# Linear attention with one column of ones per head, reciprocals per head, and the gate's two bias rows added once

## The chip, the cores and the metric

The kernel runs on one core of one Trainium2 chip. The metric is the time of one execution on the device in microseconds (us), the median of several runs. Lower is better. The core's engines are TensorE (PE in the profile, with its weight loads as PEld), VectorE (DVE), ScalarE (ACT), GpSimd (POOL) and SyncE (SP).

## What is computed

A residual stream x of 16 sequences of 64 tokens and 256 channels (1024 tokens) goes through two layers of attention and feed-forward blocks, all in float32. The change touches one block, the first self-attention, a linear attention with 16 heads of 16 channels. Cut to what matters:

```python
x = x + _L0_attn_ref(_layernorm(x, axis=-1), ...)

def _L0_attn_ref(x, Wh, bh, Wq, bq, Wk, bk, Wv, bv, beta, ln_w, ln_b, Wo, bo):
    h = x @ Wh + bh
    q = jax.nn.sigmoid(x @ Wq + bq).reshape(b, n, D, HEADS)
    k = jax.nn.sigmoid(x @ Wk + bk).reshape(b, n, D, HEADS)
    v = (x @ Wv + bv).reshape(b, n, D, HEADS)
    kv = jnp.einsum('bndh,bnmh->bdmh', k, v)
    num = jnp.einsum('bndh,bdmh->bnmh', q, kv)
    k_sum = jnp.einsum('bndh->bdh', k)
    den = jnp.einsum('bndh,bdh->bnh', q, k_sum)[:, :, None, :]
    attn = (num / den).reshape(b, n, HEADS * D)
    ln = layer norm of attn over its 256 channels, * ln_w + ln_b
    gated = ln * (h + beta)
    return jax.nn.relu(gated @ Wo + bo)
```

The denominator is one number per token and head. There is no mask over tokens, so the sums over n run over the 64 tokens of a sequence.

## The kernel before

The program is a row of stages, each one block of the model, one after the other: cross attention, this linear attention, a top-2 expert layer, a top-k cross attention with a filter and a feed-forward layer, a path attention, an expert-choice layer. A stage starts when every engine has left the one before. x stays in SBUF through all of them. The order of the work on each engine is the order of the code, and semaphores tie the engines together; nothing is reordered by a scheduler.

The stage is the function `linear_attention`. SyncE loads its weights and bias rows, eleven transfers, all counted on `w_loaded`; TensorE, ScalarE and VectorE each wait for all eleven. Meanwhile `LayerNorm` normalises x and turns it, so that channels lie on partitions. Channels are sorted by head beforehand: a head's 16 channels are neighbours, 8 heads make one half of 128 channels (`KD` = 2 halves).

The work is then done in four rounds (`PAIRS`), each for 256 tokens: two tiles u of 128 tokens, and in each tile two sequences b of 64 tokens. TensorE's order in a round is what matters:

- L833: q for 256 tokens (four matmuls), into bank 0.
- L840, L842: k and v of tile u side by side in bank 1 or 3, 512 columns; L842 adds the bias row by a matmul whose stationary operand is a row of ones (one partition deep). Ahead of each tile it waits for VectorE to have divided that tile's numerators of the round before.
- `finish_round` for the round before: wait for `gated`, four transposes (L817), wait for ScalarE to bring them to SBUF (L881), two times two matmuls with Wo (L823) and the bias row (L825).
- L847, L849, L850: h of tile u, then the bias row bh, then the row beta, both through the row of ones.
- L861: for each sequence b, k transposed times `v1`. `v1` holds per tile, half m and token 128 value columns followed by 128 columns of ones, so that one matmul of 256 columns gives k·v and, in its second 128 columns, the sum of k (repeated 128 times). The two sequences of a tile lie in rows 0 to 63 and 64 to 127 of TensorE's array.
- VectorE (L920) multiplies each of the four results, 512 elements a partition, with a mask of blocks that keeps only a head's own channels, and writes `kv` to SBUF.
- L868: q times `kv`, 256 columns for each half: 128 numerators and 128 denominators, the denominators equal within a head. It waits for VectorE's two masks of its tile.

Then VectorE's row of steps: per tile a reciprocal of all 2 x 128 denominators (L926), the multiplication with the numerators (L927) and the statistics (L928); then mean and variance (L931, L933), a square root on ScalarE (L896), and over both tiles the normalisation (L937), gain (L942), bias (L944) and the product with h (L948), which gives `gated`. After the last TensorE result of a round it adds the outcome to x (L909) and takes statistics of x (L912). ScalarE makes q and k (sigmoid), copies v into `v1` (L891), and brings the transposes (L881). GpSimd copies the next 256 tokens (L805).

The rounds overlap by a little: TensorE does q, k and v of round i + 1 while VectorE works on round i. After the fourth round nothing is left to overlap with.

In float32 each matmul of the program appears as two MATMUL records in the trace (and two weight loads), so "x16" of L861 is eight matmuls.

## Time and profile before

| | us |
|---|---|
| time of the kernel, median of 3 runs | 2489.64 (2487.96 to 2493.12) |
| the profiled execution | 2498.39 |
| its span in the trace | 2496.2 |
| the linear attention stage in it, first to last instruction | 856.8 to 985.7 |
| of it, four rounds and the finish | 864.6 to 985.7 |

The profile is one execution, with times in us from the start of the span. A busy share says how long an engine had an instruction in flight; for TensorE, whose matmuls are pipelined, the distance from one start to the next tells more than the length of one record. The granted clock of TensorE (PEclk) is a share of 2.4 GHz; it takes two levels, 1.00 (2.4 GHz) and 0.50 (1.2 GHz), so that a mean of 0.67 over a stretch means that a third of it ran at the full clock.

### The profile page before, as it was taken

The page shows a single profiled execution, that of the slowest core. Times are in us where ns is not written, and L with a number is a line of the kernel's source. Part 1 is how long each engine was busy: PE and PEld are TensorE (multiplying, and loading weights), DVE is VectorE, ACT ScalarE, POOL GpSimd, SP SyncE. Part 2 cuts the span into 40 slices and gives each one's busy share as a digit, 9 for nine tenths or more (in the row PEclk, how much of TensorE's full clock was granted, in tenths as well). Part 3 has the DMA queues.
Part 4 walks back from the last instruction along what each step waited for, and adds up shares of the span by engine and source line. Part 5 has one row for each costly group of instructions (what it writes and reads, how often), then busy time and mean ns, then how long its engine had stood idle before and what let it go on. Part 6 is the DMA issues. An engine that isn't in the chain of part 4 may idle for free. (4 is left out here: it accounts for less than half of the span.)

```text
span 2496.2 us, 61525 instructions
## 1 busy us (share of the span) xinstructions
PE 2224.3 (89%) x26428; PEld 1493.7 (60%) x26428; DVE 1420.9 (57%) x2527; ACT 980.6 (39%) x1545; POOL 576.9 (23%) x591
## 2 busy tenths in 40 slices
PE   7999999999999897998988888888898768989899
PEld 3555555555555554555555555555563468888787
DVE  4344433333333244445899999995946567776522
ACT  3444444444443421111655555553136224444321
POOL 1039700000000000000133232325304336565100
PEclk9999999999999886999999999998998879999899
DMA  3211111111110000111322222221001122222132
GB/s 95 55 28 29 28 30 53 28 28 28 55 29 2 27 0 13 32 38 41 95 83 81 74 81 78 80 81 40 1 1 36 26 44 47 36 48 28 69 124 95
DMA packets 137692, 117.91 MB, mean 47 GB/s; under 512 B 110438, under 2 KB 121978, under 8 KB 132731
## 3 DMA queue, kind: packets, MB, share of 16 engines
q1 hardware_dynamic: 133114, 114.23, 16.8%
q8 instruction: 192, 3.15, 0.5%
q10 hardware_dynamic: 4352, 0.26, 0.1%
q14 instruction: 34, 0.27, 0.0%
HBM read 107.11 MB, written 7.34 MB: 46 GB/s over the span
## 5 line engine op out<-in xcount | busy, mean ns | idle before, releaser
L676 DVE TENSOR_REDUCE xa_part_max<-psum 128x2 f32<-128x802 f32 (+1 forms) x256 | 241.9, 987 | 493.4 <-PE psum L423 493.3
L577 ACT ACTIVATE xa_probT<-psum,zero_column 128x1024 f32<-128x1024 f32 (+1 forms) x224 | 223.6, 1049 | 308.1 <-PE psum L441 308.0
L1396 POOL TENSOR_TENSOR tk_exp_all<-tk_exp_all,tk_exp_left 128x577 f32<-128x577 f32 x64 | 120.9, 1889 | 361.6 <-ACT tk_exp_left L1567 361.6
L1620 DVE MAX8 tk_top<-tk_left 128x8 f32<-128x1601 f32 x96 | 175.1, 1824 | 4.1
L1622 DVE MATCH_REPLACE8 tk_left<-tk_top,tk_left 128x1601 f32<-128x1601 f32 x96 | 173.9, 1811 | 0.0
L1486 PE MATMUL psum<-tk_ctx,tk_attnT 128*128 128x192 f32 (+1 forms) x832 | 145.9, 333 | 16.5 <-ACT tk_attnT L1573 15.7
L1466 PE MATMUL psum<-tk_ctxT,tk_qwt 97*128 97x512 f32 (+1 forms) x256 | 128.4, 585 | 34.7 <-ACT tk_ctxT L1529 34.7
L1486 PEld LDWEIGHTS psum<-tk_ctx,tk_attnT 128*128 128x128 f32 (+1 forms) x832 | 136.8, 192 | 23.8 <-ACT tk_attnT L1573 21.5
L434 PE MATMUL psum<-xa_qbd,xa_kT 32*128 32x128 f32 (+1 forms) x3328 | 124.0, 283 | 22.8 <-DVE xa_part_max L676 18.9
L464 PEld LDWEIGHTS psum<-xa_probT,xa_v 128*32 128x32 f32 x6656 | 98.8, 110 | 62.8 <-issue 62.2
L434 PEld LDWEIGHTS psum<-xa_qbd,xa_kT 32*128 32x128 f32 (+1 forms) x3328 | 103.8, 182 | 49.2 <-issue 28.3
L423 PE MATMUL psum<-xa_kT,xa_qbd 32*128 32x401 f32 (+1 forms) x1024 | 124.0, 549 | 8.8 <-DVE xa_part_max L676 4.9
L800 POOL MEMSET la_v<- 128x512 f32 x1 | 0.5, 526 | 559.0 <-remote 559.0
L1467 PE MATMUL psum<-tk_ctxT,tk_qwt 96*128 96x512 f32 (+1 forms) x256 | 126.7, 579 | 0.0
L1030 PE MATMUL psum<-m_ln_xnT,m_gate_up 128*128 128x512 f32 x272 | 122.1, 603 | 0.5 <-ACT m_scores L1051 0.5
L464 PE MATMUL psum<-xa_probT,xa_v 128*32 128x64 f32 x6656 | 116.9, 221 | 0.4 <-ACT xa_probT L577 0.4
L441 PE MATMUL psum<-xa_shift,xa_ones_of 32*128 32x512 f32 (+1 forms) x896 | 112.8, 562 | 0.0
L1466 PEld LDWEIGHTS psum<-tk_ctxT,tk_qwt 97*128 97x128 f32 x256 | 51.7, 213 | 94.4 <-issue 94.4
L406 PE MATMUL psum<-xa_wv,xa_ctx 128*128 128x256 f32 (+1 forms) x416 | 107.2, 396 | 0.8 <-ACT xa_kT L570 0.6
L395 PE MATMUL psum<-xa_ctx,xa_wk 128*128 128x401 f32 (+1 forms) x256 | 103.1, 525 | 0.3 <-ACT xa_kT L570 0.3
L406 PEld LDWEIGHTS psum<-xa_wv,xa_ctx 128*128 128x128 f32 (+1 forms) x416 | 72.4, 186 | 45.9 <-issue 24.1
L1030 PEld LDWEIGHTS psum<-m_ln_xnT,m_gate_up 128*128 128x128 f32 x272 | 52.5, 194 | 59.9 <-issue 58.5
(487 smaller groups left out, 4296.6 us busy)
## 6 DMA issues: line engine op xcount, KB each, us to landing
tk_ctx<-in_ctx SPq DMA_DIRECT2D x16, 1248.0 KB, 5.4
tk_ctxT<-in_ctxT SPq DMA_DIRECT2D x16, 1200.8 KB
ec_w<-in_ec_w SPq DMA_DIRECT2D x16, 1024.0 KB, 6.8
xa_ctx<-in_ctxT SPq DMA_DIRECT2D x16, 800.5 KB, 5.1
xa_ctx<-in_ctxT SPq DMA_DIRECT2D x32, 400.2 KB, 7.2
m_gate_up<-in_m_gate_up SPq DMA_DIRECT2D x17, 256.0 KB, 2.6
m_down<-in_m_down SPq DMA_DIRECT2D x17, 128.0 KB, 2.5
ff_w<-in_ff_w SPq DMA_DIRECT2D x2, 1024.0 KB, 5.6
```

Of the source, the lines that this page charges most:

```text
L406: mmul(out(k, side, at), ctx[:, h, 0, k * P:k * P + width(k)], wv[:, 0, :], start=(at == 0), stop=False, skip_group_check=True)
L423: mmul(ps[:, bank[j // 2] + j % 2, 0:z - a], qbd[rows, h, m].rearrange("p e t -> p (e t)"), kT[rows, h, m, a:z], start=True, stop=True).th ...
L434: mmul(ps[0:w, bank[j // 2] + j % 2, at:at + P], kT[rows, h, m, k * P:k * P + w], qbd[rows, h, m].rearrange("p e t -> p (e t)"), start=(k ...
L464: mm = mmul(ps[32 * j:32 * j + 32, 6 + h, slot * T:(slot + 1) * T], v1[0:w, k, 8 * m + 2 * j + e, :], probT[0:w, par, j // 2, j % 2, at:at ...
L577: a_.activation(probT[0:w, par, u, :, 0:n], ps[0:w, at:at + 2, 0:n], ACT.Exp, bias=core.zero[0:w, :]).then_inc(e_done, 1)
L676: v.tensor_reduce(part_max[:, n, m, 2 * u:2 * u + 2], ps[:, bank[u]:bank[u] + 2, 0:z - a], AX.X, ALU.max, negate=True).then_inc(max_step, 1)
L1030: mm = nc.tensor.matmul(ps[:, 2 * n + g, :], wgu[:, slot, k, g, :], ln.xnT[:, k, n * 512:(n + 1) * 512], start=(k == 0), stop=(k == KD - 1))
L1466: nc.tensor.matmul(flat[:, a:z], qwt[0:CH + 1, g, h, :], ctxT[0:CH + 1, h, 0, a:z], start=True, stop=False)
L1467: mm = nc.tensor.matmul(flat[:, a:z], qwt[0:CH, 2 + g, h, :], ctxT[0:CH, h, 1, a:z], start=False, stop=True)
L1486: mm = nc.tensor.matmul(flat[:, CCOL:CCOL + C], aT[0:width(c), c, :], ctx[0:width(c), h, c, :], start=(c == KC - 1), stop=(c == 7))
L1620: c.step(nc.vector.max(best, src))
L1622: c.step(nc.vector.match_replace(left[:, u % 2, :], best, src, TAKEN))
```

## The change

Three edits, all in `linear_attention`:

- `v1` has per half 8 heads of 17 columns, 16 values and a one, 136 columns (`WIDE`) in place of 256. GpSimd sets the whole of `v1` to one at the start, and ScalarE writes the values into 16 of each 17 columns. The products L861 and L868 (now L862 and L869) are 136 columns wide, the masked `kv` is 272 elements a partition in place of 512.
- The reciprocal is taken of 16 denominators a tile and token (2 halves of 8 heads) in place of 256, and broadcast over a head's 16 channels in the multiplication that follows.
- bh and beta are added once on VectorE, on one partition, before the rounds; the matmul that added beta in each tile is gone. TensorE waits for `blocks_made` to reach 2 before its first matmul of the rounds.

```diff
-        v1 = sb("v1", [P, 2, KD, 2, P])
-        kv = sb("kv", [P, 4, KD * 2 * P])
-        rden, attn = sb("rden", [P, 2, KD, P]), sb("attn", [P, 2, KD, P])
+        v1 = sb("v1", [P, 2, KD, WIDE])
+        kv = sb("kv", [P, 4, KD * WIDE])
+        rden, attn = sb("rden", [P, 2, KD, HEADS]), sb("attn", [P, 2, KD, P])
...
-            nc.gpsimd.memset(v1[:, :, :, 1, :], 1.0).then_inc(ones_made, 1)
+            nc.gpsimd.memset(v1[:], 1.0).then_inc(ones_made, 1)
...
             pe.wait_ge(ones_made, 1)
+            pe.wait_ge(blocks_made, 2)
...
-                    nc.tensor.matmul(ps[:, 2 + 2 * u, 0:D], core.ones[:], bh[:], start=False, stop=False)
-                    nc.tensor.matmul(ps[:, 2 + 2 * u, 0:D], core.ones[:], beta[:], start=False, stop=True).then_inc(h_ps, 1)
+                    nc.tensor.matmul(ps[:, 2 + 2 * u, 0:D], core.ones[:], bh[:], start=False, stop=True).then_inc(h_ps, 1)
...
-                            mm = nc.tensor.matmul(ps[:, BANK[2 * u + b], m * D:(m + 1) * D], k[rows, u, m * P:(m + 1) * P],
-                                                  v1[rows, u, m, :, :], start=True, stop=True)
+                            mm = nc.tensor.matmul(ps[:, BANK[2 * u + b], m * WIDE:(m + 1) * WIDE], k[rows, u, m * P:(m + 1) * P],
+                                                  v1[rows, u, m, :], start=True, stop=True)
...
-                    nc.scalar.activation(v1[:, u, :, 0, :], ps[:, 1 + 2 * u, D:2 * D].rearrange("p (a b) -> p a b", a=KD),
+                    nc.scalar.activation(v1[:, u].rearrange("p m (a c) -> p (m a) c", a=HEADS)[:, :, 0:HEAD],
+                                         ps[:, 1 + 2 * u, D:2 * D].rearrange("p (n c) -> p n c", c=HEAD),
                                          ACT.Copy).then_inc(v_sb, 1)
...
+            nc.vector.tensor_tensor(bh[:], bh[:], beta[:], ALU.add).then_inc(blocks_made, 1)
+            dve.wait_ge(blocks_made, 2)
+            mask = blocks[:].unsqueeze(1).unsqueeze(3).broadcast_to([P, KD, HEADS, HEAD + 1])
...
-                    c.link(nc.vector.reciprocal(rden[:, u, :, :], nd[:, :, 1, :]))
-                    c.link(nc.vector.tensor_tensor(attn[:, u, :, :], nd[:, :, 0, :], rden[:, u, :, :], ALU.mult))
+                    c.link(nc.vector.reciprocal(inverse, nd[:, :, HEAD]))
+                    c.link(nc.vector.tensor_tensor(attn[:, u].rearrange("p m (a c) -> p (m a) c", c=HEAD), nd[:, :, 0:HEAD],
+                                                   inverse.unsqueeze(2).broadcast_to([P, KD * HEADS, HEAD]), ALU.mult))
```

On TensorE, in the first round, this stood between v of the second tile and the end of the round (an output's shape stands at the end of a row, with the count of such instructions in a row; the loop over rounds 2 to 4 has the same, behind `finish_round`):

```order
L847 MATMUL psum<-la_wh,la_xt 128x256 x2
L849 MATMUL psum<-la_bh,ones_row 128x256
L850 MATMUL psum<-la_beta,ones_row 128x256
L847 MATMUL psum<-la_wh,la_xt 128x256 x2
L849 MATMUL psum<-la_bh,ones_row 128x256
L850 MATMUL psum<-la_beta,ones_row 128x256
L861 MATMUL psum<-la_v,la_k 128x256 x8
L868 MATMUL psum<-la_kv,la_qT 64x256 x8
```

And this stands there now:

```order
L849 MATMUL psum<-la_wh,la_xt 128x256 x2
L851 MATMUL psum<-la_bh,ones_row 128x256
L849 MATMUL psum<-la_wh,la_xt 128x256 x2
L851 MATMUL psum<-la_bh,ones_row 128x256
L862 MATMUL psum<-la_v,la_k 128x136 x8
L869 MATMUL psum<-la_kv,la_qT 64x136 x8
```

Nothing has moved; two matmuls a round are gone, and two kinds are narrower.

On VectorE, in the first round, this stood between the load of the weights and the end of the first tile's division:

```order
L903 TENSOR_REDUCE la_blocks<-ident 128x8
L920 TENSOR_TENSOR la_kv<-psum,la_blocks 128x512 x4
L926 RECIPROCAL la_rden<-psum 128x256
L927 TENSOR_TENSOR la_attn<-psum,la_rden 128x256
L928 BN_STATS la_stats<-la_attn 128x6
```

And this stands there now:

```order
L905 TENSOR_REDUCE la_blocks<-ident 128x8
L906 TENSOR_TENSOR la_bh<-la_bh,la_beta 1x256
L923 TENSOR_TENSOR la_kv<-psum,la_blocks 128x272 x4
L930 RECIPROCAL la_rden<-psum 128x16
L931 TENSOR_TENSOR la_attn<-psum,la_rden 128x256
L933 BN_STATS la_stats<-la_attn 128x6
```

One instruction is new, ahead of the rounds; in each round the same instructions stand in the same order, the masks and reciprocals with fewer elements.

## Rows read from the trace of the kernel before

**Rows 1.** The head of the page.

```profile
span 2496.2 us, 61525 instructions
```

**Rows 2.** Busy time by stretch: start:end, length, PE, PEld, DVE, ACT, POOL, PEclk, DMA.

```profile
864.60:884.00 19.40, 19.11 (x69) 11.14 (x69) 3.67 (x5) 4.90 (x8) 0.62 (x1) 0.83 0.00 0
884.00:905.80 21.80, 20.15 (x86) 11.11 (x84) 12.36 (x25) 5.69 (x10) 0.62 (x1) 1.00 0.00 1
905.80:936.60 30.80, 29.53 (x86) 16.43 (x84) 12.48 (x25) 5.61 (x10) 0.62 (x1) 0.67 0.00 0
967.40:976.00 8.60, 0.16 (x3) 0.04 (x1) 7.80 (x17) 0.29 (x1) 0.00 (x0) 0.65 0.00 1
```

**Rows 3.** Timeline of PE, first to third round: start, us, what, [idle before <-releaser].

```profile
878.00 3.66 PE L861 MATMUL psum<-la_v,la_k 64*128 64x256 f32 x16
...
900.58 0.59 PE L850 MATMUL psum<-la_beta,ones_row 1*128 1x256 f32 x2
901.10 2.10 PE L861 MATMUL psum<-la_v,la_k 64*128 64x256 f32 x16
903.61 2.29 PE L868 MATMUL psum<-la_kv,la_qT 128*64 128x256 f32 x16 [0.41 <-DVE la_kv L920]
905.83 1.99 PE L833 MATMUL psum<-la_xt,la_wq 128*128 128x256 f32 x8
...
912.43 1.12 PE L842 MATMUL psum<-la_bkv,ones_row 1*128 1x512 f32 x2
...
915.48 2.07 PE L823 MATMUL psum<-la_wo,la_gT 128*128 128x256 f32 x4 [0.69 <-ACT la_gT L881]
```

**Rows 4.** Timeline of PE, end of the third and of the fourth round, half clock.

```profile
929.79 3.95 PE L861 MATMUL psum<-la_v,la_k 64*128 64x256 f32 x16
...
936.63 1.99 PE L833 MATMUL psum<-la_xt,la_wq 128*128 128x256 f32 x8
...
959.73 1.06 PE L850 MATMUL psum<-la_beta,ones_row 1*128 1x256 f32 x2
960.72 3.95 PE L861 MATMUL psum<-la_v,la_k 64*128 64x256 f32 x16
```

**Rows 5.** Timeline of ACT, around the transposes of the fourth round.

```profile
944.81 0.41 ACT L891 ACTIVATE la_v<-psum 128x256 f32<-128x256 f32 x1
945.75 0.60 ACT L881 ACTIVATE la_gT<-psum 128x512 f32<-128x512 f32 x1 [0.53 <-PE psum L817]
```

**Rows 6.** DVE by form: busy us, mean ns | idle before, releaser.

```profile
L926 DVE RECIPROCAL la_rden<-psum 128x256 f32<-128x256 f32 x8 | 14.0, 1748 | 1.6 <-PE psum L868 1.6
L920 DVE TENSOR_TENSOR la_kv<-psum,la_blocks 128x512 f32<-128x512 f32 x16 | 10.2, 686 | 36.8 <-PE psum L861 36.7
L927 DVE TENSOR_TENSOR la_attn<-psum,la_rden 128x256 f32<-128x256 f32 x8 | 3.4, 425 | 0.3
L935 DVE RECIPROCAL la_std<-la_std 128x2 f32<-128x2 f32 x4 | 0.7, 166 | 1.4 <-ACT la_std L896 1.4
L903 DVE TENSOR_REDUCE la_blocks<-ident 128x8 f32<-128x128 f32 x1 | 0.3, 288 | 2.7 <-DMA la_bias<-in_la_bias 2.7
...
L1088 DVE TENSOR_TENSOR m_route<-m_part 128x128 f32<-128x128 f32 x1 | 0.4, 391 | 0.0
```

**Rows 7.** Timeline of DVE after the fourth round's products.

```profile
966.63 1.76 DVE L926 RECIPROCAL la_rden<-psum 128x256 f32<-128x256 f32 x1 [0.81 <-PE psum L868]
...
971.46 0.43 DVE L928 BATCH_NORM_STATS2 la_stats<-la_attn 128x6 f32<-128x256 f32 x1
...
975.16 0.75 DVE L948 TENSOR_TENSOR la_attn<-la_attn,psum 128x256 f32<-128x256 f32 x2
```

**Rows 8.** Timelines: weight loads at full clock, narrow matmuls at half clock.

```profile
883.98 1.38 PEld L833 LDWEIGHTS psum<-la_xt,la_wq 128*128 128x128 f32 x7 [0.38 <-issue]
...
991.68 6.84 PE L1019 MATMUL psum<-m_router,m_ln_xnT 128*128 128x16 f32 x32
```

**Rows 9.** Timeline: the first matmul of the rounds.

```profile
864.62 0.77 PE L833 MATMUL psum<-la_xt,la_wq 128*128 128x256 f32 x1 [1.45 <-POOL la_xt L805]
```

More of the change, by code:

```diff
@@ L759, in linear_attention @@
     nc, ins, ps = core.nc, core.ins, core.psum
-    PAIRS = TILES // 2
+    PAIRS, HEAD = TILES // 2, 16
+    HEADS, WIDE = P // HEAD, P + P // HEAD
     with ExitStack() as stack:
@@ L867, in _ @@
                         for m in range(KD):
-                            mm = nc.tensor.matmul(ps[T * b:T * b + T, 1 + 2 * u, m * D:(m + 1) * D],
+                            mm = nc.tensor.matmul(ps[T * b:T * b + T, 1 + 2 * u, m * WIDE:(m + 1) * WIDE],
                                                   qT[:, m, u * P + T * b:u * P + T * b + T],
-                                                  kv[:, 2 * u + b, m * D:(m + 1) * D], start=True, stop=True)
+                                                  kv[:, 2 * u + b, m * WIDE:(m + 1) * WIDE], start=True, stop=True)
                     mm.then_inc(nd_ps, 1)
@@ L903, in _ @@
             nc.vector.reduce_sum(blocks[:], core.ident[:].rearrange("p (a c) -> p a c", c=16), AX.X).then_inc(blocks_made, 1)
-            dve.wait_ge(blocks_made, 1)
-            mask = blocks[:].unsqueeze(1).unsqueeze(3).broadcast_to([P, 4, P // 16, 16])
+            nc.vector.tensor_tensor(bh[:], bh[:], beta[:], ALU.add).then_inc(blocks_made, 1)
+            dve.wait_ge(blocks_made, 2)
+            mask = blocks[:].unsqueeze(1).unsqueeze(3).broadcast_to([P, KD, HEADS, HEAD + 1])
             def add(i):
@@ L919, in _ @@
                     dve.wait_ge(ktv_ps, 4 * i + n + 1)
-                    nc.vector.tensor_tensor(kv[:, n, :].rearrange("p (m a c) -> p m a c", m=4, c=16),
-                                            ps[:, bank, :].rearrange("p (m a c) -> p m a c", m=4, c=16), mask,
+                    nc.vector.tensor_tensor(kv[:, n, :].rearrange("p (m a c) -> p m a c", m=KD, c=HEAD + 1),
+                                            ps[:, bank, 0:KD * WIDE].rearrange("p (m a c) -> p m a c", m=KD, c=HEAD + 1), mask,
                                             ALU.mult).then_inc(ktv_sb, 1)
                 for u in range(2):
-                    nd = ps[:, 1 + 2 * u, :].rearrange("p (m w n) -> p m w n", m=KD, w=2)
+                    nd = ps[:, 1 + 2 * u, 0:KD * WIDE].rearrange("p (n c) -> p n c", c=HEAD + 1)
+                    inverse = rden[:, u].rearrange("p m a -> p (m a)")
                     dve.wait_ge(nd_ps, 2 * i + u + 1)
-                    c.link(nc.vector.reciprocal(rden[:, u, :, :], nd[:, :, 1, :]))
-                    c.link(nc.vector.tensor_tensor(attn[:, u, :, :], nd[:, :, 0, :], rden[:, u, :, :], ALU.mult))
+                    c.link(nc.vector.reciprocal(inverse, nd[:, :, HEAD]))
+                    c.link(nc.vector.tensor_tensor(attn[:, u].rearrange("p m (a c) -> p (m a) c", c=HEAD), nd[:, :, 0:HEAD],
+                                                   inverse.unsqueeze(2).broadcast_to([P, KD * HEADS, HEAD]), ALU.mult))
                     c.step(nc.vector.bn_stats(stats[:, u, :], attn[:, u, :, :].rearrange("p a b -> p (a b)")))
```

## The prediction

> **What bounds the kernel now.** The stages run one after the other, so only the linear attention stage can change: 121 us from its first q matmul to its end, of a span of 2496.2 us [rows 1]. I read the busy time by stretch first. In rounds one to three TensorE is busy for 19.1 of 19.4, 20.2 of 21.8 and 29.5 of 30.8 us, VectorE for 3.7, 12.4 and 12.5 [rows 2]. TensorE sets the time of the rounds; the fourth reads like the third. After the fourth this turns round: for 8.6 us TensorE has 0.16 us of work and VectorE 7.8 [rows 2]. So what leaves TensorE counts in every round, what leaves VectorE counts in two places only: where TensorE waits for the masks (0.41 us ahead of L868 [rows 3]) and in the tail after the fourth round.
>
> The second thing to see is the clock. Rounds two and three hold the same instructions and take 21.8 us at a granted clock of 1.00 and 30.8 at 0.67 [rows 2]. The clock fell from 2.4 to 1.2 GHz behind the transposes of the third round's finish (L823 takes 2.07 us there [rows 3]), where TensorE had just done a bias matmul of one row, waited, turned four blocks, and waited again for ScalarE. It rose again near the end of the products L861 and L868, while L833 at 936.63 already runs in 1.99 us [rows 4]. The fourth round repeats this. Time saved on TensorE therefore has two prices.
>
> **The beta matmuls (L850).** From start to the next start one takes 0.52 us at the full clock (900.58 to 901.10 [rows 3]) and 0.99 at the half (959.73 to 960.72 [rows 4]). There are eight, all on TensorE's unbroken row of work: four in rounds one and two at full clock, four in the others at half. 4 x 0.52 + 4 x 0.99 = 6.0 us.
>
> **The stretch L861 to the next L833.** L861 takes 2.10 us at full clock and 3.95 at half [rows 3, 4]. What halving the clock added, 1.85 us, is the part that scales with columns; 0.25 us is fixed. At 136 of 256 columns 1.85 becomes 0.98, so L861 takes 1.2 us at full and 2.2 at half. L868 has as many records and columns and gains alike.
>
> At full clock the stretch is 4.73 us (901.10 to 905.83 [rows 3]): the first tile's products (1.15 with the hand-over), four masks in a row (2.5) and the second tile's L868 (1.0). A mask takes 686 ns for 512 elements, and a multiplication of 256 takes 425 [rows 6], so 1.02 ns an element and 441 ns for 272; four in a row about 1.55 us. New: 0.7 + 1.55 + 0.65, say 3.0. At half clock it is 6.84 us (929.79 to 936.63 [rows 4]), all of L861, two masks and a tile of L868. New: 2.2 + 0.9 + 1.2 = 4.3 us.
>
> Round one took 5.98 us (878.00 to 883.98 [rows 3, 8]) at a mixed clock; between 3.0 and 4.3 I take 3.9, as L861 took 3.66 us there, near the half clock's 3.95: 2.1 saved. Round two: 1.7. Round three: 2.5, of which I give back 0.9, since the clock was back only by 936.63, 6.8 us after L861 began; if it comes back at the same distance, the stretch of 4.3 us is over before, and up to 2.5 us of work behind it run at half, which cost up to 1.25. That leaves 1.6. Together 5.4 us.
>
> Two bounds on this. A matmul cannot follow faster than its weights are loaded. L1019 has only 16 columns, and its 32 records, each with a load of 128 columns, take 6.84 us at half clock, 0.21 each [rows 8]. The new pair of records needs 3.7 / 8 x 136 / 256 = 0.25 us at half clock, just above, so the gain stays; if the two halves of the array were loaded one after the other, a pair would need 0.43 and nothing would be gained there (a rival below).
>
> TensorE's weight loads bear on the same point. In L833, 128 rows deep, seven loads take 1.38 us, 0.20 each, while eight matmuls with 256 columns take 1.99, 0.25 each [rows 3, 8]: load and stream lie side by side. The Trainium skill (TensorE: Matmul & The Clock Gate, Part 3, The mechanism) says that a load overlaps running matmuls only where the row groups differ. By that rule L833 and L868, which use all rows, would pay load and stream in turn, 0.4 us for a record of L833. The trace doesn't agree here, and I go by the trace.
>
> **The reciprocals (L926).** 1748 ns for 256 elements and 166 for 2 [rows 6] make 6.23 ns an element, 253 ns for 16; 1.5 us less a tile, 3.0 a round. In rounds one to three TensorE works beside them, and only the wait for `gated` ahead of the transposes goes. What is late next is ScalarE: its copy of v ended at 945.22 and the copy of the transposes began at 945.75 [rows 5]. That one can now begin 0.53 us earlier and no more. Over three rounds that is at most 1.6 us; I take 1.4.
>
> **The tail.** From L861 of the fourth round (960.72 [rows 4]) to the end of L948 (975.91 [rows 7]) 15.2 us pass. New: L861 2.2, masks of the second tile to 3.1, its L868 to 4.3; the first tile's reciprocal, multiplication and statistics end at 4.4, beside that. Then the second tile's 0.28 + 0.46 + 0.43 give 5.6, and the rest, 4.0 us from the end of its statistics (971.89 to 975.91 [rows 7]), is unchanged: 9.6. Saved: 5.6 us.
>
> **The start.** TensorE began at 864.62, after VectorE's reduction of 0.29 us had waited for the last transfer [rows 6, 9]. The sum of the two rows comes behind it. No row adds 256 elements on one partition; between 166 ns (2 elements) and 425 (256 on all partitions) [rows 6] I take 425. TensorE waits for it, with all of round one behind: 0.3 us lost. GpSimd's memset of 544 in place of 512 elements is done long before.
>
> **Strided accesses.** The copy of v now writes, and the division reads, 16 of each 17 elements. L1088, which writes elements far apart, takes 391 ns for 128 [rows 6] where 1.02 ns an element gives 294: at worst 0.8 ns an element, 0.2 us for 256. That would take back 0.2 to 0.4 in each of three rounds (ScalarE) and 0.4 in the tail, 1.5 us in all. Runs of 16 are nearer to contiguous: I take nothing, and keep 1.5 for the range. The Trainium skill (SBUF — State Buffer, Door 1: The DMA port swizzle) says that a line has 16 bytes and each access that crosses to a new one pays; by it a run of 16 floats off its line touches 5 lines in place of 4, a quarter more. No run yet shows that here.
>
> **The sum.** 6.0 + 5.4 + 1.4 + 5.6 - 0.3 = 18.1 us with the clock falling where it fell. But the clock is part of it. The new rounds cost about 21.8 - 3.1 = 18.7 us at full and 30.8 - 4.1 = 26.7 with the fall, so each fall that doesn't happen gives 8. The fall followed a stretch poor in work between L842 and L823, which gets 0.5 us shorter, and fell in two of three loop rounds. The runs shown lie 5 us apart, so the pattern is not the same each time, and a median stands near a mean over patterns. I count a quarter of a fall: 2 us. Saved: 20 us. The profiled execution took 2498.39 us around its span of 2496.2, 8.75 above the median; its stage may have been one of the dearer ones, but the rest of the program is not touched. From the median, 2489.6 - 20 = 2469.5 us; its profile would read 2478.
>
> **The rivals.**
> *The clock stays up.* Without the beta rows and with shorter waits it falls in no loop round. The second round shows that this can be (clock 1.00 over 21.8 us [rows 2]). Two falls less: 18.1 + 16 = 34 us saved, 2456. Against it: the waits for ScalarE and the row of bias before them stay.
>
> *The narrow products are not faster,* for the loads or for a fixed price. Then L850, the masks (0.5 to 0.7 in each of three rounds), the 1.4 and, in the tail, 3.0 + 0.9 remain: 6.0 + 1.8 + 1.4 + 3.9 - 0.3 = 12.8 saved, 2477. For it: half of a product's length is not columns once it is short. Against it: L861 followed the clock by 1.85 of 2.10 us.
>
> *The clock doesn't come back, slower than before.* Place: the dense row L861, L868, at whose end the clock rose in rounds three and four. It shrinks from 6.8 to 4.3 us and now has a wait inside. If it no longer brings the clock back, L833 to L842, 7.7 us at full clock (905.83 to 913.55 [rows 3]), takes 14.6 in rounds two to four and about 14.6 in the first. Round one would be 24.9, rounds two to four 32.9 each with 5.3 for the tail and 9.7 for the finish: 138.6 against 121, so 2507. It decides from about three of the four rounds: one costs 7 beyond the forecast's 26.7 rounds, and 20 are to be lost. Against it: L833 and L840 follow at once and are as dense.
>
> **How the numbers follow.** Forecast, with one fall more or less: 0.70, 2461 to 2477 with its own bounds. Clock up: 0.14. No narrower products, or the strided loss on top: 0.11, to 2479. Clock lost: 0.03, and 0.02 for an outcome within 0.2%, between the last two. About 0.2% (5 us) is what a measurement of this kernel can tell from no change. The range 2459 to 2479 leaves out most of the clock-up case and the lost clock. Faster 0.95, same 0.02, slower 0.03.
>
> **What would show it.** L850 gone; L862 at 1.2 us (full) or 2.2 (half) for x16; L923 at 441 ns, L930 at 253; L931 near 425 and the copy of v at 0.39 to 0.41 us. The wait of L819 for L953 gone from the loop rounds, and L882 right behind the copy of v. From L862 of the fourth round to the end of L953 9.6 us. First q matmul 0.3 us later. Rounds of 18.7 us at clock 1.00 and about 27 where it fell. I would be wrong if the rounds shrank by less than 3 us at equal clock, or if a mean clock in rounds two to four differed from 0.67 to 1.00.

## The result and the profile after

| | us | runs |
|---|---|---|
| before, on the same chip | 2491.38 (2487.05 to 2499.01) | 6 |
| after | 2474.43 (2463.38 to 2478.57) | 6 |
| ratio after / before | 0.9922, 95% interval 0.9899 to 0.9944 | |
| the profiled execution, before and after | 2498.39 and 2477.20 | |

The change makes the kernel 0.78% faster: 17.0 us between the medians, 19.4 us by the ratio. The forecast was 2469.5 us, 20 saved. In a later section one of five runs, the profiled one of the changed kernel in two stages (974.56 us), is over 1.5% longer than the fastest of its kernel and counts as slow, so that what it enters stands there with it and without it.

The head of the page, after [rows 1]:

```profile
span 2475.5 us, 61494 instructions
```

The span fell by 20.7 us. Where they come from is read by stretch (start:end, length, then busy time of PE, PEld, DVE, ACT, POOL, the granted clock, DMA). The first three lines are rounds one to three, then comes the fourth up to its products; the last line is a stage far behind the change, the path attention.

```profile
864.10:881.00 16.90, 16.52 (x64) 8.98 (x64) 1.99 (x6) 4.90 (x8) 0.62 (x1) 0.82 0.00 0
881.00:906.60 25.60, 24.86 (x82) 13.91 (x80) 8.84 (x26) 5.69 (x10) 0.62 (x1) 0.69 0.00 1
906.60:925.80 19.20, 18.14 (x82) 10.08 (x80) 8.32 (x24) 5.69 (x10) 0.62 (x1) 0.97 0.00 0
925.80:941.60 15.80, 15.06 (x51) 7.76 (x49) 6.49 (x19) 5.68 (x10) 0.00 (x0) 1.00 0.00 0
...
1852.10:2322.10 470.00, 397.61 (x8984) 339.22 (x8984) 319.21 (x682) 193.14 (x419) 228.03 (x219) 0.88 0.21 35
```

The same stretch of the kernel before:

```profile
1880.30:2345.20 464.90, 393.83 (x8985) 335.36 (x8985) 317.71 (x682) 193.01 (x419) 228.01 (x219) 0.89 0.21 36
```

Against [rows 2], round by round: 19.4 to 16.9, 21.8 to 25.6, 30.8 to 19.2, the fourth up to its products 24.1 to 15.8 (from 936.63 to 960.72 in [rows 4]), the tail 15.2 to 8.6 (941.60 to 950.24). From the first q matmul to the last addition to x the stage took 120.3 us and takes 95.1, 25.2 less. Round two became longer, though it holds less: the clock fell in it (0.69) and had not before (1.00). In rounds three and four it is the other way round. So lines can be compared at equal clock only: a loop round without a fall takes 18.7 us (19.2 less what is left of the fall in it; 18.7 in a further profile below), with a fall 25.6.

Some 4.6 us of the 25.2 came back in later stages, which hold the same instructions: 5.1 more in the path attention (the two lines above), 2.3 more in the expert-choice layer, and 2.8 less in the expert layer. VectorE, ScalarE and GpSimd are as busy there as before, within 1.5 us in the path attention; the path attention has 115 us at the half clock in place of 103.

TensorE, rounds one to four (start, us, what, idle time before and its releaser):

```profile
864.06 3.75 PE L835 MATMUL psum<-la_xt,la_wq 128*128 128x256 f32 x8 [1.79 <-DVE la_bh L906]
...
878.03 1.30 PE L862 MATMUL psum<-la_v,la_k 64*128 64x136 f32 x16
...
881.03 1.99 PE L835 MATMUL psum<-la_xt,la_wq 128*128 128x256 f32 x8
...
887.63 1.12 PE L844 MATMUL psum<-la_bkv,ones_row 1*128 1x512 f32 x2
888.68 0.66 PE L819 MATMUL psum<-ident,la_attn 128*128 128x128 f32 x4
890.08 1.65 PE L825 MATMUL psum<-la_wo,la_gT 128*128 128x256 f32 x4 [0.74 <-ACT la_gT L882]
...
895.96 2.08 PE L849 MATMUL psum<-la_wh,la_xt 128*128 128x256 f32 x4
...
902.26 2.35 PE L862 MATMUL psum<-la_v,la_k 64*128 64x136 f32 x16
...
906.60 2.48 PE L835 MATMUL psum<-la_xt,la_wq 128*128 128x256 f32 x8
...
919.51 1.13 PE L849 MATMUL psum<-la_wh,la_xt 128*128 128x256 f32 x4
...
922.88 1.30 PE L862 MATMUL psum<-la_v,la_k 64*128 64x136 f32 x16
...
941.60 1.30 PE L862 MATMUL psum<-la_v,la_k 64*128 64x136 f32 x16
```

L850 is gone. L862 takes 1.30 us at the full clock and 2.35 at the half, where L861 took 2.10 and 3.95. The distance to the next q is 3.00 in round one and 4.34 in round two. L819 follows L844 at once; its wait for VectorE is gone. L825 still waits, 0.74 us, for ScalarE, and falls to the half clock in round two (1.65 us).

h of two tiles goes from L849 to L862, at the half clock from 895.96 and at the full from 919.51. In the kernel before it began here:

```profile
896.87 1.13 PE L847 MATMUL psum<-la_wh,la_xt 128*128 128x256 f32 x4
...
921.78 2.08 PE L847 MATMUL psum<-la_wh,la_xt 128*128 128x256 f32 x4
```

Up to L861 (901.10 and 929.79 [rows 3, 4]) it took 4.23 us at the full clock and 8.01 at the half; now it takes 3.37 and 6.30.

VectorE by form (line, form, count | busy us, mean ns | idle before, releaser), which answers to [rows 6]:

```profile
L923 DVE TENSOR_TENSOR la_kv<-psum,la_blocks 128x272 f32<-128x272 f32 x16 | 6.0, 434 | 25.5 <-PE psum L862 25.3
L931 DVE TENSOR_TENSOR la_attn<-psum,la_rden 128x256 f32<-128x256 f32 x8 | 3.4, 425 | 0.3
L930 DVE RECIPROCAL la_rden<-psum 128x16 f32<-128x16 f32 x8 | 2.0, 250 | 0.8 <-PE psum L869 0.5
L906 DVE TENSOR_TENSOR la_bh<-la_bh,la_beta 1x256 f32<-1x256 f32 x1 | 0.8, 779 | 0.0
```

Timeline: the start on VectorE and GpSimd, and ScalarE around the transposes of the third round.

```profile
862.86 0.29 DVE L905 TENSOR_REDUCE la_blocks<-ident 128x8 f32<-128x128 f32 x1 [2.39 <-DMA la_bias<-in_la_bias]
862.96 0.61 POOL L806 COPY la_xt<-la_ln_xnT 128x512 f32<-128x512 f32 x1 [6.16 <-ACT la_ln_xnT L201]
863.07 0.78 DVE L906 TENSOR_TENSOR la_bh<-la_bh,la_beta 1x256 f32<-1x256 f32 x1
...
915.23 0.38 ACT L892 ACTIVATE la_v<-psum 128x256 f32<-128x256 f32 x1
915.49 0.60 ACT L882 ACTIVATE la_gT<-psum 128x512 f32<-128x512 f32 x1
```

The addition took 779 ns, not 425, and TensorE starts behind it. ScalarE brings the transposes right behind its copy of v; it is what TensorE now waits for.

### The profile page after: what moved, and what is told of

It is laid out like the page before. It is cut to its first block and busy times, and to the rows that moved or that the text cites. A ratio compares the mean times of both kernels' runs of the same rounds, so it can differ in the third digit from the quotient of the medians.

```text
span 2475.5 us, 61494 instructions
## 1 busy us (share of the span) xinstructions
PE 2206.0 (89%) x26412; PEld 1484.4 (60%) x26412; DVE 1407.0 (57%) x2528; ACT 981.1 (40%) x1545; POOL 577.1 (23%) x591
## 5 line engine op out<-in xcount | busy, mean ns | idle before, releaser
L434 PE MATMUL psum<-xa_qbd,xa_kT 32*128 32x128 f32 (+1 forms) x3328 | 123.6, 282 | 22.1 <-DVE xa_part_max L676 18.9
```

The source lines that it names most:

```text
L434: mmul(ps[0:w, bank[j // 2] + j % 2, at:at + P], kT[rows, h, m, k * P:k * P + w], qbd[rows, h, m].rearrange("p e t -> p (e t)"), start=(k ...
```

## The experiments

Four explanations stood against each other; the expectations call them theories A to D. A is the forecast's own: each edit has its direct price at a given clock, and the prices add. B: the divisions carry nearly the whole gain. C and D say that what decides is how often the clock falls. By C the rows of bias bring the fall. By D the waits around the transposes do: the wait for VectorE, and behind it that for ScalarE. "Divisions" stands for the edit that takes fewer reciprocals.

### One part of the change alone, and the change again

The beta rows alone, put into the kernel before:

```diff
+            pe.wait_ge(blocks_made, 2)
...
-                    nc.tensor.matmul(ps[:, 2 + 2 * u, 0:D], core.ones[:], bh[:], start=False, stop=False)
-                    nc.tensor.matmul(ps[:, 2 + 2 * u, 0:D], core.ones[:], beta[:], start=False, stop=True).then_inc(h_ps, 1)
+                    nc.tensor.matmul(ps[:, 2 + 2 * u, 0:D], core.ones[:], bh[:], start=False, stop=True).then_inc(h_ps, 1)
...
+            nc.vector.tensor_tensor(bh[:], bh[:], beta[:], ALU.add).then_inc(blocks_made, 1)
```

> The kernel before with one edit: bh and beta added once on VectorE, the beta matmuls gone, TensorE waiting for the sum at the start. Theory A (TensorE's row of work): eight matmuls at 0.52 us (full clock) or 0.99 (half) leave, 4.2 to 7.9 us, less about 0.6 us at the start (the addition took 779 ns in the changed kernel's trace): 4 to 7 us faster. Theory B (the division on VectorE carries the gain): within 1 us of before. Theory C (the rows of bias are what lets the clock fall, so their going keeps it up): 12 us or more faster, with fewer falls in rounds two to four than two.

The columns and divisions without the beta part, in the kernel after:

```diff
-            pe.wait_ge(blocks_made, 2)
...
-                    nc.tensor.matmul(ps[:, 2 + 2 * u, 0:D], core.ones[:], bh[:], start=False, stop=True).then_inc(h_ps, 1)
+                    nc.tensor.matmul(ps[:, 2 + 2 * u, 0:D], core.ones[:], bh[:], start=False, stop=False)
+                    nc.tensor.matmul(ps[:, 2 + 2 * u, 0:D], core.ones[:], beta[:], start=False, stop=True).then_inc(h_ps, 1)
...
-            nc.vector.tensor_tensor(bh[:], bh[:], beta[:], ALU.add).then_inc(blocks_made, 1)
```

> The changed kernel with the beta matmuls and the two bias rows as before: only the narrow products, masks and reciprocals. Theory A: 18 to 20 us less what the first run gives, 12 to 14 us faster; a product L862 (x16) at 1.3 us full clock and 2.35 half as in the changed kernel, the distance from its first matmul in the fourth round to the end of the product with h about 9 us. Theory B (division): the same, since both edits are in it. Theory C (bias rows and the clock): under 10 us.

The divisions alone, in the kernel before (the columns stay 256, all ones are still multiplied):

```diff
-                    nd = ps[:, 1 + 2 * u, :].rearrange("p (m w n) -> p m w n", m=KD, w=2)
+                    nd = ps[:, 1 + 2 * u, :].rearrange("p (m w a c) -> p m w a c", m=KD, w=2, c=16)
...
-                    c.link(nc.vector.reciprocal(rden[:, u, :, :], nd[:, :, 1, :]))
+                    c.link(nc.vector.reciprocal(rden[:, u, :, :], nd[:, :, 1, :, 0]))
```

> The kernel before with one edit: the reciprocal taken of one of the 16 equal denominators of each head, 16 a tile in place of 256, broadcast in the multiplication; products and masks stay 256 and 512 wide. Theory A: 3.0 us in the tail after the fourth round and up to 1.4 us ahead of the transposes, 4 to 4.5 us faster. Theory B (the division carries the gain): 12 us or more faster.

The changed kernel once more, without an edit:

> The changed kernel once more, for a second profile and more times: is the pattern of the clock a matter of the run? Theory A: 15 to 21 us faster than before; rounds two to four 18.7 us each where the clock stays at 1.00 and 25 to 27 where it falls, with another pattern than in the first profile (there it fell in round two alone). Rival: the pattern belongs to the program, and it falls in round two alone again.

Measured, against the kernel before on the same chip (2487.27 us):

| | median us | ratio, 95% interval | by the ratio | by the forecast's terms |
|---|---|---|---|---|
| beta rows alone | 2489.96 | 0.9988 (0.9965 to 1.001) | -3 | -5.7 |
| columns and divisions | 2481.85 | 0.9957 (0.9936 to 0.9978) | -11 | -12.4 |
| divisions alone | 2475.55 | 0.9934 (0.9906 to 0.9961) | -16 | -4.4 |
| the change again | 2475.26 | 0.993 (0.9902 to 0.9958) | -17 | -18.1 |

The divisions alone bring as much as the whole change. The forecast's terms don't allow that: 4.4 us lies outside the interval, 10 to 23 us. B had said so, without a reason why. The interval of the beta rows, 9 us less to 2 more, holds both nothing and the forecast's 5.7, and excludes C's 12. Columns and divisions read 11 us, between A's 12 to 14 and C's under 10. The other two edits together add nothing on top of the divisions that these runs can tell. The changed kernel's second profile had no fall in its loop rounds and a stage of 86.7 us against 95.1, so the pattern belongs to the run and not to the kernel:

```profile
883.60:902.40 18.80, 17.75 (x83) 9.77 (x81) 8.57 (x25) 5.68 (x10) 0.61 (x1) 1.00 0.00 1
902.40:921.10 18.70, 17.65 (x83) 9.71 (x81) 8.52 (x25) 5.68 (x10) 0.62 (x1) 1.00 0.00 0
...
1850.30:2315.40 465.10, 393.24 (x8984) 334.90 (x8984) 317.17 (x682) 192.99 (x419) 227.72 (x219) 0.89 0.21 36
```

Its path attention took 465.1 us, as before the change. So the 5 us given back there in the first profile are not a property of the changed kernel either.

### The same in a program of two stages

In the full program the runs of one kernel lie far apart: 13.5 us for the changed one (8 runs), 27 for the one before (2483.09 to 2510.21, 27 runs). The next kernels leave out the last four stages, so that only the cross attention and the linear attention are left; their times are compared with each other alone. The first four of them (before, after, divisions alone, gap filled) ran on one chip, the other three on a second one. There the full kernel before took 2487.54 us, against 2491.31 on the first, 0.15% less, which is about 1.5 us (an estimate) of these 983; a difference across the two chips is no surer than that. The edit stands on top of each kernel:

```diff
-STAGES = tuple(range(6))
+STAGES = (0, 1)
```

First the two kernels themselves, and the divisions alone (five runs each, medians below).

> The kernel before cut to its first two stages, cross attention and linear attention; the four later stages are left out, so that the clock's pattern in them no longer adds to the spread. About 985 us, the yardstick of the next three runs. Both theories: a spread of 10 us or more, since the stage holds two or three falls of the clock at 7 to 9 us each, and their number differs by run.

> The changed kernel cut to its first two stages. Theory A (the sum of the prediction, 18 us plus a part of a fall): 18 to 22 us less than the cut kernel before. Rival (the full kernels' ratios, by which the whole change is worth no more than the reciprocals alone): about 12 us less.

> The kernel before with the reciprocals per head alone, cut to its first two stages. Theory A, direct price only: 4.4 us less than the cut kernel before (3.0 in the tail, 1.4 ahead of the transposes). Theory D (the wait for VectorE ahead of the transposes also decides whether the clock falls there, and the wait is gone): 10 to 15 us less, and in its trace no fall in rounds two to four at the transposes or one at most.

Before 983.29 us, after 965.94, the divisions alone 972.55. The whole change saves 17.4 us without the later stages, between A's 18 to 22 and the rival's 12. The divisions alone save 10.7, where their terms are 4.4; the other two edits together add 6.6, where their terms are 13.7. Without the changed kernel's longest run its median is 963.2, the whole change saves 20.1 and the other two edits 9.3.

The stretches say why. Rounds two, three and four (to its products) of the kernel before, in two stages:

```profile
884.90:906.90 22.00, 20.14 (x86) 11.09 (x84) 12.56 (x25) 5.57 (x10) 0.61 (x1) 1.00 0.00 0
906.90:936.50 29.60, 28.16 (x86) 15.40 (x84) 12.61 (x25) 5.64 (x10) 0.61 (x1) 0.71 0.00 0
936.50:953.70 17.20, 16.05 (x56) 8.54 (x54) 8.89 (x20) 5.68 (x10) 0.00 (x0) 1.00 0.00 0
```

Rounds two and three with the divisions alone:

```profile
883.80:905.20 21.40, 20.15 (x86) 11.13 (x84) 9.62 (x25) 5.68 (x10) 0.62 (x1) 1.00 0.00 1
905.20:926.60 21.40, 20.15 (x87) 11.14 (x85) 9.63 (x25) 5.68 (x10) 0.62 (x1) 1.00 0.00 0
```

TensorE has the same 20.15 us of work in a round. What went is the wait for VectorE ahead of the transposes, and in this profile no loop round has a fall any more. The length of that wait alone doesn't say in which round the clock falls: in the kernel before it was 0.66 us in round two, without a fall, and 0.56 in round three, where the clock fell.

```profile
893.25 0.66 PE L817 MATMUL psum<-ident,la_attn 128*128 128x128 f32 x4 [0.66 <-DVE la_attn L948]
894.59 1.13 PE L823 MATMUL psum<-la_wo,la_gT 128*128 128x256 f32 x4 [0.69 <-ACT la_gT L881]
...
915.21 0.66 PE L817 MATMUL psum<-ident,la_attn 128*128 128x128 f32 x4 [0.56 <-DVE la_attn L948]
916.55 1.55 PE L823 MATMUL psum<-la_wo,la_gT 128*128 128x256 f32 x4 [0.69 <-ACT la_gT L881]
```

### The wait put back, and the wait for ScalarE filled

If the waits around the transposes matter beyond their length, VectorE made late again must cost more than the lateness, and work put in ScalarE's gap must give more than it fills. First the changed kernel with an idle reciprocal of 240 elements ahead of each division; it makes VectorE about as late as it was before, or a little later (1.65 + 0.25 us against 1.75):

```diff
+                    nc.vector.reciprocal(idle[:, 0:D - HEADS * KD], gain[:, 0:D - HEADS * KD])
                     c.link(nc.vector.reciprocal(inverse, nd[:, :, HEAD]))
```

> The changed kernel, cut to its first two stages, with VectorE made late again: ahead of each reciprocal one more reciprocal of 240 elements that nobody reads, about 1.65 us, so that the product with h comes as late as in the kernel before. Direct price: 3.3 us in the tail and the wait ahead of the transposes back, under 1 us in each of three rounds: 4 to 6 us more than the cut changed kernel, 970 to 972. Theory D (waits at that place make the clock fall more often): 8 us or more, 974 and above.

Then the changed kernel in which TensorE does h of the next first tile between the transposes and the wait for ScalarE, and in which VectorE adds the bias rows behind GpSimd's copy, with TensorE waiting for them only ahead of h:

```diff
-            pe.wait_ge(blocks_made, 2)
...
                 mm.then_inc(turned, 1)
+                if between:
+                    between()
                 pe.wait_ge(gT_ready, i + 1)
...
-                    finish_round(i - 1)
-                for u in range(2):
+                    finish_round(i - 1, lambda: gate(0))
+                if first:
+                    pe.wait_ge(blocks_made, 2)
+                for u in ((0, 1) if first else (1,)):
...
+            dve.wait_ge(xt_ready, 1)
             nc.vector.tensor_tensor(bh[:], bh[:], beta[:], ALU.add).then_inc(blocks_made, 1)
```

> The changed kernel with two more edits, cut to its first two stages: h of the first tile is computed between the transposes and the product with Wo, so that TensorE has work while ScalarE copies; and TensorE waits for the sum of bh and beta only ahead of its first use, while VectorE adds behind GpSimd's first copy. Theory D: 0.9 us of waiting less in each of three rounds, 0.8 at the start, and no fall of the clock in the loop rounds: 4 to 10 us less than the cut changed kernel, with a spread under 5 us. Theory A alone: 3 to 4 us less, spread unchanged. The addition: 425 ns if the 779 came from GpSimd's copy beside it, 779 again if they are the price of a single partition.

With VectorE late: 979.79 us, 13.9 more than the changed kernel (16.6 without that kernel's longest run; on the second chip). Its timeline has the idle reciprocal and the wait that came back:

```profile
880.18 1.65 DVE L931 RECIPROCAL la_idle<-la_gain 128x240 f32<-128x240 f32 x1
...
889.54 0.66 PE L820 MATMUL psum<-ident,la_attn 128*128 128x128 f32 x4 [1.06 <-DVE la_attn L955]
```

Directly it costs 1.0 us in each of three rounds (19.7 at clock 1.00 against 18.7) and 3.0 in the tail (from L863 at 950.25 to L820 at 963.12, 12.87 us at the half clock, against 9.85 from L862 to L819 in the changed kernel in two stages): 6 in all. The rest is put down to the clock, which fell in two of three rounds of its profile:

```profile
880.80:900.50 19.70, 17.64 (x82) 9.61 (x80) 11.42 (x27) 5.58 (x10) 0.62 (x1) 1.00 0.00 1
900.50:927.30 26.80, 25.06 (x82) 13.91 (x80) 11.42 (x27) 5.58 (x10) 0.62 (x1) 0.68 0.00 0
927.30:950.30 23.00, 21.24 (x52) 10.53 (x50) 9.68 (x22) 5.58 (x10) 0.00 (x0) 0.71 0.00 0
```

That profile alone shows nothing: the changed kernel's own in two stages, its longest run, has two falls as well, in rounds two and four:

```profile
890.72 1.63 PE L825 MATMUL psum<-la_wo,la_gT 128*128 128x256 f32 x4 [0.74 <-ACT la_gT L882]
...
935.49 2.01 PE L825 MATMUL psum<-la_wo,la_gT 128*128 128x256 f32 x4 [0.74 <-ACT la_gT L882]
```

The clocks of all five runs say more; they stand at the end of the next part.

With the gap filled: 954.93 us, 11.0 less than the changed kernel (D had 4 to 10) and 28.4 less than the one before. Its five runs lie 1.6 us apart (954.7 to 956.25), those of the changed kernel 15 (959.81 to 974.56). Without that kernel's longest run the gain is 8.3 us and the spread 7.6. No loop round has a fall:

```profile
880.20:897.90 17.70, 17.39 (x82) 9.70 (x80) 8.49 (x25) 5.69 (x10) 0.62 (x1) 1.00 0.00 1
897.90:915.70 17.80, 17.49 (x83) 9.75 (x81) 8.61 (x25) 5.69 (x10) 0.62 (x1) 1.00 0.00 0
```

Its timeline, the start and the second round's transposes; L816 is h, L832 the product with Wo:

```profile
863.75 0.61 POOL L806 COPY la_xt<-la_ln_xnT 128x512 f32<-128x512 f32 x1 [6.16 <-ACT la_ln_xnT L201]
864.40 0.41 DVE L913 TENSOR_TENSOR la_bh<-la_bh,la_beta 1x256 f32<-1x256 f32 x1 [0.29 <-POOL la_xt L806]
864.51 3.69 PE L842 MATMUL psum<-la_xt,la_wq 128*128 128x256 f32 x8 [1.45 <-POOL la_xt L806]
...
887.89 0.66 PE L824 MATMUL psum<-ident,la_attn 128*128 128x128 f32 x4
888.38 1.03 PE L816 MATMUL psum<-la_wh,la_xt 128*128 128x256 f32 x4
889.34 0.69 PE L818 MATMUL psum<-la_bh,ones_row 1*128 1x256 f32 x2
889.97 1.13 PE L832 MATMUL psum<-la_wo,la_gT 128*128 128x256 f32 x4
```

L832 waits for nothing. A round is 1.0 us shorter at equal clock, three of them 3 us; the other 8 of the 11 (5 of the 8.3) are put down to the falls that don't happen, but for a few tenths at the start.

### The other two edits in two stages

The edits of the beta rows alone, and of columns and divisions without the beta part, as above, with two stages:

> The kernel before with the beta matmuls alone gone, cut to its first two stages. Theory A: 4 to 7 us less than the cut kernel before (983.3), so 976 to 979. Rival (the full kernel with this edit was not faster beyond its interval): within 2 us of it.

> The changed kernel with the beta matmuls as before, cut to its first two stages: narrow products, masks and reciprocals. Theory A: 12 to 14 us less than the cut kernel before, 969 to 971. Rival from the full kernels (10.7 us by the reciprocals alone, 5 to 10 by all three): no more than the reciprocals alone, 972 to 974, because the beta rows let the clock fall behind h as they did in the second profile.

The beta rows alone: 986.35 us, 3.1 more than before, where A had 976 to 979. That is across the two chips, and the full program had read 3 less by its ratio; so they save less than their 5.7, and a loss is not sure. A round with the fall got shorter (28.3 and 28.8 us, against 30.8 in [rows 2]), but the clock fell in two rounds and not in one. All five runs lie within 2.8 us, and the full program's profile of this edit had the same pattern:

```profile
885.20:913.50 28.30, 27.07 (x82) 14.68 (x80) 12.29 (x25) 5.65 (x10) 0.61 (x1) 0.70 0.00 1
913.50:942.30 28.80, 26.96 (x83) 14.50 (x81) 12.98 (x25) 5.57 (x10) 0.61 (x1) 0.70 0.00 0
```

So fewer rows of bias behind h don't keep the clock up; the row ahead of the transposes (L842) stands in every kernel here, also in the one without a fall. Columns and divisions without the beta part: 970.91 us, 12.4 less than before, as the forecast's terms have it, with two falls in its profile. The edits don't add: the columns give 1.7 us beyond the divisions, where their terms are 8.0, and the beta rows on top of both give 5.0 (7.7 without the longest run), where alone they gave nothing. Falls per loop (rounds two to four) in the profiles of all kernels:

| | wait for VectorE, us | wait for ScalarE, us | falls |
|---|---|---|---|
| before, full and two stages | 0.45 to 0.69, 0.46 to 0.66 | 0.69 | 2 and 1 |
| beta rows alone, full and two stages | 0.43 to 0.90, 0.44 to 0.87 | 0.69 | 2 and 2 |
| divisions alone, full and two stages | none | 0.74 | 0 and 0 |
| columns and divisions, full and two stages | none | 0.74 | 1 and 2 |
| after, twice full and two stages | none | 0.74 | 1, 0 and 2 |
| after with VectorE late | 1.05 to 1.07 | 0.69 | 2 |
| after with the gap filled, two stages and full | none | none | 0 and 0 |

(Stretches of 3.4 us at the half clock are not counted as falls. The divisions alone have one in round three of the full program and one at the products of round four in two stages; columns and divisions have such ones too.)

A profile is one run. For all five of a kernel in two stages, the span and its mean granted clock give the time at the half clock, 2 x (1 - mean) x span, as only two levels occur. Half of it is, as an estimate, what it cost, since the matmuls take nearly twice as long there (1.13 and 2.08 us for the four records of L825).

| two stages | median us | at half clock, five runs (median), us | median less half of that |
|---|---|---|---|
| before | 983.29 | 57 to 89 (61) | 953 |
| divisions alone | 972.55 | 39 to 57 (47) | 949 |
| after | 965.94 | 36 to 78 (58) | 937 |
| after with the gap filled | 954.93 | 38 to 42 (42) | 934 |
| after with VectorE late (second chip) | 979.79 | 64 to 74 (74) | 943 |
| beta rows alone (second chip) | 986.35 | 73 to 81 (73) | 950 |
| columns and divisions (second chip) | 970.91 | 52 to 82 (64) | 939 |

The last column comes near the direct prices: 3 saved by the beta rows, 4 by the divisions, 14 by columns and divisions, 16 by all, 3 by the filled gap, 6 lost with VectorE late. What is left over is the clock: 7 us for the divisions alone, 8 for the filled gap, 8 for VectorE late. So the waits around the transposes bring falls beyond their own length. Less work on TensorE beside the same wait went with more time at the half clock (64 against 47 us for the columns, 73 against 61 for the beta rows), which is why these two edits gave less than their price when they stood without the others.

### The filled gap in the full program

The same edit as in two stages, with all six:

> The whole program with the changed kernel and the two edits of the last run (h of the first tile between the transposes and the product with Wo; the sum of bh and beta behind GpSimd's first copy and waited for only at its first use). The cut kernel gained 11 us over the cut changed kernel and 28 over the cut kernel before. Theory D: the same here, 28 us less than before, 2462 to 2464. Rival: the four stages behind give part of it back, 2468 or more.

2465.24 us (2462.86 to 2469.73), against 2487.54 before: 0.9896 (0.9863 to 0.993). That is 26 us less than before by the ratio and 22 by the medians, and 8.5 less than the changed kernel by its ratio of 0.993. It lies between the 2462 to 2464 of D and the rival's 2468. Its stage took 83.4 us. It is the best version seen.

## Why the prediction was right or wrong

The total was near: 20 saved in the forecast, 17.0 by the medians and 19.4 by the ratio. Its terms, at equal clock, by its steps:

- **L850.** Gone, and with it 0.43 us a matmul at full clock (4.23 to 3.37 us for two tiles) and 0.86 at half (8.01 to 6.30), where 0.52 and 0.99 were forecast. The row of bh ahead of it took 0.54 us to the next start and takes 0.63 now that it stands last. With four at either clock the term is 5.2 us, not 6.0.
- **The stretch to the next q.** L862 takes 1.30 and 2.35 us (forecast 1.2 and 2.2), the stretch 2.92 at full clock (3.0) and 4.34 at half (4.3). In round one it took 3.0, not 3.9: by then the clock was back. The mask takes 434 ns (441), the reciprocal 250 (253). The rival of narrow products that gain nothing is out.
- **The wait before the transposes.** Gone; from the first q to L819 7.66 us in place of 8.17 to 8.42. ScalarE is late next, as said: L819 to L825 takes 1.40 in place of 1.35. From the first q to L825 the three loop rounds save 0.47, 0.60 and 0.72, 1.8 us together, where 1.4 were taken and 1.6 was called the most.
- **The tail.** 8.64 us, mostly at full clock. At a half clock like that of [rows 4] it is 9.79 in the two-stage kernel's profile, forecast 9.6, so 5.4 are saved there, forecast 5.6. Full clock against full clock it saved 4.3 (12.94 in the two-stage kernel before, to 8.64).
- **The start.** The addition took 779 ns where 425 were taken as the top of the range. With GpSimd's copy ahead of it and not beside it, it takes 414. Beside it, it ended at 863.85, 0.28 us after the copy (863.57). The Trainium skill (SBUF — State Buffer, Who interferes with whom) says that a VectorE instruction with both inputs in SBUF contends with a GpSimd instruction that reads SBUF; the pair 779 and 414 agrees. With the gap filled the first q matmul follows that copy by 0.15 us (864.36 to 864.51), here by 0.49 (863.57 to 864.06): 0.34 us later, forecast 0.3. It was less than the addition's own 0.78, since most of it ran beside the copy.
- **Strided accesses.** No price: the multiplication L931 reads 16 of 17 elements from PSUM in 425 ns, as before; the copy of v writes them to SBUF in 0.38 us. The quarter more that the forecast had worked out from the Trainium skill (SBUF — State Buffer, Door 1: The DMA port swizzle) would make, as an estimate, 0.5 us of the 0.41 that this copy took before ([rows 5]); the trace doesn't agree.
- **A round.** 18.7 at full clock as forecast, 25.6 with the fall (forecast 26.7). A fall costs 6.9 us now, not 8.

**The step that failed** is the sum's last: "each fall that doesn't happen gives 8 ... I count a quarter of a fall: 2 us", and with it that each edit was priced at a clock that stays where it was. The clock is no small addition. The divisions, priced at 1.4 for the wait and 3.0 for the tail, save 10.7 alone (two stages), as the time at the half clock falls from 61 to 47 us. The columns, priced at 8.0, add 1.7 to that, and the beta rows, priced at 5.7 with the start, save nothing alone that the runs show. Together these errors nearly cancel: 17.4 us in two stages, or 20.1. The changed kernel has about as long at the half clock as the one before (58 and 61 us), so its total is near the sum at a fixed clock. That it is, although the edits move the clock one by one, is luck.

The condition of the rival "the clock stays up" came true in a single execution, the changed kernel's second profile. Its stage took 33.6 us less than in the profile before, as the rival's 34 had it; its time, 2468.41 us, is 18.9 below the median before on that chip, and not near 2456. With the wait for ScalarE filled the clock stays up in the loop. "The clock doesn't come back" didn't happen: L835 at 906.60 takes 2.48 us, between its 1.99 at full clock and twice that, so the clock rose inside it, some 5 us after L862 began. The clock came back with the shorter products too.

**What stays open.** What it is about the waits that brings the fall, their length, their place or the share of idle time in a round, was not parted; a wait of 0.66 us passed without one and a shorter one in the same run did not. Why the beta rows alone have their fall in two rounds each time was not tried: that their shorter rounds meet the transposes in the same state again is argued only. Nor was it tried whether the pattern in this stage sets that in the later ones; 4.6 us came back there in one profile, and none of it in the path attention of the second. The price of the filled gap was not parted from that of the later addition, which is under half a microsecond at the start.

## What to carry to other kernels

Where TensorE's clock falls in some rounds and not in others, price an edit twice, at the clock that the profile shows and with one fall more or less; the second number can be larger and of either sign. Work taken off TensorE beside a wait that stays can be given back by the clock, while half a microsecond of waiting that goes can give several times its length. Before cutting a dense kernel's work, look for independent matmuls to put in the short waits around its transposes: here, in two stages, that gave 3 us of waiting and 5 to 8 of clock, and runs that agree.

## What the runs showed of the hardware

- Two waits, 0.43 to 1.07 us and 0.69, with four transposes between them, are followed in some rounds by a fall to 1.2 GHz that lasts most of the round and costs 7 to 9 us (30.8 against 21.8, 25.6 against 18.7). With only the second (0.74) it still comes in some executions; with neither it came in no loop round of two profiles.
- The falls are not the same from run to run of one kernel: five two-stage runs of the changed kernel had 36 to 78 us at the half clock and lie 15 us apart (7.6 without the longest), those with the gap filled 38 to 42, and 1.6 apart.
- An addition of 256 elements on one partition takes 414 ns, about as long as a multiplication of 256 on 128 partitions (425), and 779 beside a GpSimd copy of 0.61 us.
- Eight matmuls over 136 in place of 256 columns take 1.30 us in place of 2.10 at full clock, and 2.35 in place of 3.95 at half. By these figures about 0.4 and 0.5 us of them don't go with the columns, where the forecast had 0.25.
